# Values of two key steps in one group, with four probability buffers

## The chip, the cores and the metric

One core of one Trainium2 chip. The metric is the device time of one execution of the whole program, in microseconds (us). A run's profile is one execution; its span is the time from its first to its last instruction.

## The reference, cut to what matters

Attention over 4 sequences of 1024 tokens, width 256, 16 heads of 16 elements, then a layer norm, a mixture of 16 experts with two chosen, and a second layer norm. The change lies in the attention:

```python
q = rope(jnp.transpose(q, (0, 2, 1, 3)), Lc)
k = rope(jnp.transpose(k, (0, 2, 1, 3)), Lc)
att = jnp.einsum('bhqd,bhkd->bhqk', q, k) * scale
att = jax.nn.softmax(att, axis=-1)
out = jnp.einsum('bhqk,bhkd->bhqd', att, v)
x = _layernorm(x + out @ w_proj)
x = _layernorm(x + ffn(x))
```

## The kernel before

The attention runs in 16 units: a unit is one sequence and four heads. A unit has 16 steps; step s holds one key tile of 128 keys (s mod 8) against one half of the queries (512, s div 8), for the four heads.

Four products per head and step matter here, on TensorE in program order, each from its own function:

- `scores` (L292 to L300): keys times queries, bf16, the negated row maximum as two extra rows, into one of three PSUM banks `scores_ps`. Called S here. It waits until the exponential three products before has read its bank.
- `rowmax_scores` (L278 to L290): the same scores, for a unit 12 steps ahead (`LEAD`), turned so that queries lie on partitions, into one of three banks `rowmax_ps`. Called M here. It waits until the reduction three products before has read its bank.
- `values` (L302 to L314): probabilities times values, f32, four heads side by side in four column strips of 32 of the array, all accumulating in `acc_ps`. Called V here. An f32 product is two instructions (half passes), so a step's V is 8 half passes.

VectorE reduces each M to its row maximum (L466). ScalarE takes the exponential of each S into `probs` (L431), of which there are two buffers, by step parity; before the first head of a step it waits for the V of two steps before.

The unit's code (`unit`, L316 on for TensorE) runs steps 3 to 18, where 16 to 18 are steps 0 to 2 of the next unit. In each step TensorE issues S, M four times in turn, then V of the step before. So V of step 7 stands behind the products of step 8, and V of step 15 behind those of step 16. Behind V come, in some steps, other products: projections of queries and keys for the unit after next (steps 3 and 6, L255), projection of values (step 9, L263), transposition of the negated maxima (steps 5 and 13, L269, a small one), transposition of the accumulated output (steps 11 and 18, L275).

ScalarE, beside the exponentials, copies projections and casts their high part (behind steps 4, 7 and 10; L397, L403, L409) and copies the accumulator (steps 8 and 16; L414). VectorE, beside the reductions, splits the maxima (steps 3 and 11, L472 to L479), shuffles for the rotary embedding (steps 5 and 8, L460), copies the turned maxima (steps 5 and 13, L487) and normalises (steps 11 and 18, L493, L496). GpSimd does the rotary embedding and the split in three bf16 parts for the unit after next (L550 to L561). SP issues the DMAs that write these parts, place the maxima and load the stacks.

Two units are the body of a hardware loop that runs seven times (units 0 to 13). Unit 14 projects nothing more, and in unit 15 there are no M from step 4 on. An opening part ahead of the loop takes the maxima of unit 0.

Of the kernel before, what the change touches and what calls it, by code (L numbers as in the profile page):

```python
# [6 lines left out]
P = 128  # L7
B, L, D, HEADS, HD = 4, 1024, 256, 16, 16
T = B * L
EXPERTS, F = 16, 128  # L10
EPS = 1e-5

HG = 4
# [3 lines left out]
HALF = 512  # L17
STEPS = KT * (L // HALF)
BANKS = 3
EXP_COUNT = 2  # L20

LEAD = 12
# [7 lines left out]
VW = 32  # L30
# [29 lines left out]
def attention(nc, x_t, w_units, cos_t, sin_t, eye, parts_dram, attn, load_weights):  # L60
# [5 lines left out]
    with ExitStack() as ctx:  # L66
# [23 lines left out]
        swapped = sb("swapped", [P, 2, HALF])  # L90
        term_c = sb("term_c", [P, HALF])
        term_s = sb("term_s", [P, HALF])
        second_c = sb("second_c", [P, HALF])
        second_s = sb("second_s", [P, HALF])
        roped = sb("roped", [P, 2, HALF])
        rest = sb("rest", [P, HALF])
        part = [sb(f"part{n}", [P, 2, HALF], BF16) for n in range(PARTS)]
# [1 line left out]
        v_sb = [sb(f"v_sb{p}", [P, KT, HG, VW]) for p in range(2)]  # L99
        q_st = [sb(f"q_st{p}", [ROWS + M_ROWS, 2, HG, HALF], BF16) for p in range(2)]  # L100
        k_st = [sb(f"k_st{p}", [ROWS + M_ROWS, HG, L], BF16) for p in range(2)]
        probs = [sb(f"probs{p}", [P, HG, HALF]) for p in range(2)]
        halfmax = sb("halfmax", [P, 4, HG, 2])
        negmax = sb("negmax", [P, HG, 4])
        negmax_parts = sb("negmax_parts", [P, M_ROWS, HG, 4], BF16)
# [143 lines left out]
        def _(pe):  # L249
# [51 lines left out]

            def values(v, par, s, first=False):  # L302

                step = v * STEPS + s
                pe.wait_ge(probs_ready, v * (STEPS * HG * EXP_COUNT) + (s * HG + HG) * EXP_COUNT)
                if s == 0:
                    pe.wait_ge(v_placed, v + 1)
                if s % KT == 0 and not first:
                    pe.wait_ge(acc_copied, v * 2 + s // KT)
                for g in range(HG):  # L310
                    last = nc.tensor.matmul(acc_ps[g * VW:(g + 1) * VW, :], v_sb[par][:, s % KT, g, :],  # L311
                                            probs[s % 2][:, g, :], start=(s % KT == 0), stop=(s % KT == KT - 1),
                                            skip_group_check=True)
                last.then_inc(pv_done, 1)  # L314

            def unit(u, par, this, next_, after):  # L316
                opening = not this
                if opening:

                    pe.wait_ge(v_copied, 1)  # L320
                    project_qk(1, 0, 0)
                    pe.wait_ge(raw_copied, 3)
                    project_qk(1, 0, 1)
                    pe.wait_ge(raw_copied, 4)
                    project_v(1)
                    pe.wait_ge(consts, 3 * 16)
                    pe.wait_ge(ones_set, 3)
                for s in range(CUT, STEPS + CUT):
                    v, vpar, vs, exists = step_of(u, par, s, this, next_)
                    w, wpar, ws, more = maxima_of(u, par, s, this, next_)  # L330
                    at_start = opening and s == STEPS

                    for g in range(HG):
                        if exists:
                            scores(v, vpar, vs, g, first=at_start)
                        if more:
                            rowmax_scores(w, wpar, ws, g, first=opening)
                    if this and s == STEPS:
                        values(u, par, STEPS - 1)
                    elif exists and vs > 0:  # L340
                        values(v, vpar, vs - 1, first=opening)

                    if s == CUT and this and after:
                        pe.wait_ge(out_done, u * 2 + 1)
                        project_qk(u + 2, pair_of(u, par), 0)
                    if s == CUT + 2 and this:
                        if after:
                            pe.wait_ge(raw_copied, u * 2 + 5)
                        else:
                            pe.wait_ge(out_done, u * 2 + 1)  # L350
                        turn_negmax(u, 1)
                    if s == CUT + 3 and this and after:
                        pe.wait_ge(negmax_copied, u * 2 + 2)
                        project_qk(u + 2, pair_of(u, par), 1)
                    if s == CUT + 6 and this and after:
                        pe.wait_ge(raw_copied, u * 2 + 6)
                        project_v(u + 2)
                    if s == 11 and this:
                        if after:
                            pe.wait_ge(v_copied, u + 3)  # L360
                        else:
                            pe.wait_ge(negmax_copied, u * 2 + 2)
                        turn_out(u, 0)
                    if s == 13 and next_:
                        if this:
                            pe.wait_ge(out_done, u * 2 + 2)
                        else:
                            pe.wait_ge(v_copied, u + 3)
                        turn_negmax(u + 1, 0)
                    if s == STEPS + 2 and this:  # L370
                        if next_:
                            pe.wait_ge(negmax_copied, u * 2 + 3)
                        else:
                            pe.wait_ge(out_done, u * 2 + 2)
                        turn_out(u, 1)
                if opening:
                    pe.wait_ge(negmax_copied, 1)
# [13 lines left out]
        def _(act):  # L391
# [24 lines left out]
            def unit(u, par, this, next_, after):  # L416
# [6 lines left out]
                for s in range(CUT, STEPS + CUT):  # L423
                    v, vpar, vs, exists = step_of(u, par, s, this, next_)
                    if exists:
                        step = v * STEPS + vs
                        for g in range(HG):
                            act.wait_ge(scores_ready, step * HG + (g + 1))
                            if g == 0 and (this or vs > 1):
                                act.wait_ge(pv_done, step - 1)  # L430
                            nc.scalar.activation(probs[vs % 2][:, g, :], scores_ps[(vs * HG + g) % BANKS][:, :], ACT.Exp,  # L431
                                                 scale=SCALE).then_inc(probs_ready, EXP_COUNT)
                    if s == CUT + 1 and this and after:
                        copy_raw(u + 2, 0)
                    if s == CUT + 4 and this and after:
                        copy_raw(u + 2, 1)
                        part_hi(u + 2, 0)
                    if s == 8 and this:
                        copy_acc(u, 0)
                    if s == CUT + 7 and this and after:  # L440
                        copy_v(u + 2)
                        part_hi(u + 2, 1)
                    if s == STEPS and this:
                        copy_acc(u, 1)
# [10 lines left out]
        def _(dve):  # L455
# [72 lines left out]
            swap(0, 0)  # L528
            swap(0, 1)

            nc.vector.tensor_tensor(second_c[:, :], raw[:, 1, :], cos_sb[:, HALF:], ALU.mult).then_inc(second_step, 1)
            dve.wait_ge(swap_done, 2)
            nc.vector.tensor_tensor(second_s[:, :], swapped[:, 1, :], sin_sb[:, HALF:], ALU.mult).then_inc(second_step, 1)
            dve.wait_ge(second_step, 2)
            nc.vector.tensor_tensor(roped[:, 1, :], second_c[:, :], second_s[:, :], ALU.add).then_inc(second_roped, 1)
            dve.wait_ge(second_hi, 1)
            nc.vector.tensor_tensor(second_c[:, :], roped[:, 1, :], part[0][:, 1, :], ALU.subtract).then_inc(second_step, 1)
            nc.vector.tensor_tensor(part[1][:, 1, :], roped[:, 1, :], part[0][:, 1, :], ALU.subtract).then_inc(second_step, 1)
            dve.wait_ge(second_step, 4)
            nc.vector.tensor_tensor(part[2][:, 1, :], second_c[:, :], part[1][:, 1, :], ALU.subtract).then_inc(second_lo, 1)  # L540
            nc.vector.memset(k_st[1][ROWS:ROWS + M_ROWS, :, :], 1.0).then_inc(ones_set, 1)
            units(dve, unit)

# [766 lines left out]
def transformer_block(nc, x, x_t, w_units, w_proj, gate_w, bias, shared_gate, shared_up, shared_down, gate_up, down,  # L1310
# [7 lines left out]
    with ExitStack() as ctx:  # L1318
# [4 lines left out]
            return ctx.enter_context(nc.semaphore(name))  # L1323

        router = sb("router", [P, TILES * EXPERTS])
        chosen = sb("chosen", [P, 2, TILES, EXPERTS])
        gains = sb("gains", [P, 2 * TILES])
        slots = sb("slots", [P, PICKS], U32)
        fetch_ids = sb("fetch_ids", [P, ROUTED_TILES], U32)
        tile_weights = sb("tile_weights", [1, ROUTED_TILES], I32)  # L1330
        bias_sb = sb("bias_sb", [P, EXPERTS])
        before_sb = sb("before_sb", [P, P])
        falling = sb("falling", [P, EXPERTS])
        restart = sb("restart", [P, EXPERTS, TILES])
        tile_no = sb("tile_no", [P, ROUTED_TILES])
        weights = sb("weights", [P, (EXPERTS + 1) * W_ROW])
        weights_loaded = sem("weights_loaded")
        constants_loaded = sem("constants_loaded")
# [21 lines left out]
        attn_held = ExitStack()  # L1360
        attn = attn_held.enter_context(nc.sbuf_tensor("attn", [P, UNITS * KT * HG * HD], F32))
        attention(nc, x_t, w_units, cos_t, sin_t, eye, parts_dram, attn, load_weights)
        x1 = sb("x1", [P, TILES * D], side="right")
        x1_t = sb("x1_t", [P, TILES * D], side="right")
        norm_router(nc, x, w_proj, gate_w, eye, attn, rows_dram, router, x1, x1_t, x1_stored, load_constants)
# [63 lines left out]
```

## Time and profile before

| | us |
|---|---|
| median of three runs (lowest, highest) | 1399.5 (1396.39, 1404.37) |
| the profiled execution | 1396.91 |
| its span | 1395.0 |
| TensorE busy in the span | 1165.9 |
| VectorE busy | 922.0 |
| ScalarE busy | 672.8 |
| GpSimd busy | 420.4 |

An engine is busy while one of its instructions runs; instructions of one engine can overlap, so that a count times a mean duration can exceed the busy time. What an engine waited for before an instruction stands in brackets with the one that ended the wait.

### The profile page before, as it was taken

To read this page: it belongs to the slowest core of one execution; us is meant where nothing else is said; L and a number is where in the kernel's file an instruction comes from. 1 tells how busy PE (TensorE), PEld (TensorE's weight loads), DVE (VectorE), ACT (ScalarE), POOL (GpSimd) and SP (SyncE) were. 2 spreads that over 40 slices of the span, in tenths; PEclk is the share of its full clock that TensorE was granted. 3 is DMA by queue.
4 is the path that set the end of the run, shared out by engine and by line. 5 is a ranking of instruction groups with operands and counts; after the bars stand their busy time and mean duration, and the time that the engine had idled before them with its cause. 6 is when DMAs were issued, how large, how long until landed. Compare 5 with 4: busy or idle time off the path is not lost. (4 is left out here: it accounts for less than half of the span.)

```text
span 1395.0 us, 23805 instructions
## 1 busy us (share of the span) xinstructions
PE 1165.9 (84%) x6194; PEld 530.8 (38%) x6195; DVE 922.0 (66%) x1743; ACT 672.8 (48%) x1291; POOL 420.4 (30%) x391
## 2 busy tenths in 40 slices
PE   5599989989999998999899899999798839998000
PEld 3023323333332332333233233332496528887000
DVE  4588777877877777687687678783276654444344
ACT  1046656665665666566566567677332202222012
POOL 4313314133141331413224042100121435551775
PEclk9579999999999999999999999999898959999555
DMA  2532240331404124033240403504450015554344
GB/s 93 107 46 49 39 94 17 58 86 23 70 21 84 44 41 93 12 63 78 28 74 14 91 29 46 104 2 138 136 152 31 1 36 146 152 151 118 93 137 134
DMA packets 67754, 102.12 MB, mean 73 GB/s; under 512 B 10592, under 2 KB 57312, under 8 KB 64608
## 3 DMA queue, kind: packets, MB, share of 16 engines
q1 hardware_dynamic: 60768, 82.48, 25.9%
q0 software_dynamic: 6912, 18.88, 5.2%
q14 instruction: 55, 0.45, 0.1%
q8 instruction: 19, 0.31, 0.1%
HBM read 69.61 MB, written 31.46 MB: 72 GB/s over the span
## 5 line engine op out<-in xcount | busy, mean ns | idle before, releaser
L466 DVE TENSOR_REDUCE halfmax<-rowmax_ps 128x1 f32<-128x512 f32 x1024 | 635.3, 682 | 208.5 <-PE rowmax_ps L288 207.9
L431 ACT ACTIVATE probs<-scores_ps 128x512 f32<-128x512 f32 x1024 | 531.4, 608 | 347.5 <-PE scores_ps L299 326.6
L288 PE MATMUL rowmax_ps<-k_st,q_st 96*128 96x512 bf16 x1024 | 403.2, 395 | 33.6 <-DMA q_st<-parts_dram 17.5
L299 PE MATMUL scores_ps<-q_st,k_st 98*128 98x512 bf16 x1024 | 390.8, 385 | 29.8 <-ACT probs L431 19.2
L311 PE MATMUL acc_ps<-probs,v_sb 128*32 128x512 f32 x2048 | 278.0, 615 | 0.1
L299 PEld LDWEIGHTS scores_ps<-q_st,k_st 98*128 98x128 bf16 x1024 | 100.0, 98 | 293.8 <-ACT probs L431 171.8
L288 PEld LDWEIGHTS rowmax_ps<-k_st,q_st 96*128 96x128 bf16 x1024 | 100.7, 98 | 170.3 <-DVE halfmax L466 77.2
L550 POOL TENSOR_TENSOR term_c<-raw,cos_sb 128x512 f32<-128x512 f32 x31 | 39.4, 1269 | 308.2 <-DVE swapped L460 308.2
L1080 POOL DMA_INDIRECT rows<-rows_dram,fetch_ids x80 | 75.8, 948 | 74.2 <-PE rows_t_ps L1105 40.6
L1116 PE MATMUL gate_up_ps<-weights,rows_t 128*128 x320 | 79.1, 391 | 4.5 <-issue 4.5
L255 PE MATMUL misc_ps<-xt_sb,w_sb 128*128 128x512 f32 x128 | 72.4, 693 | 11.2 <-DMA xt_sb<-in_x_t 7.3
L566 POOL COPY v_sb<-v_raw 128x512 f32<-128x512 f32 x16 | 9.7, 609 | 222.8 <-PE acc_ps L311 222.8
L558 POOL TENSOR_TENSOR rest<-roped,part 128x512 f32<-128x512 f32 x31 | 35.9, 1157 | 127.6 <-ACT part L409 127.6
L311 PEld LDWEIGHTS acc_ps<-probs,v_sb 128*32 128x32 f32 x2048 | 40.5, 108 | 87.4 <-ACT probs L431 76.3
L1247 POOL DMA_INDIRECT routed<-out_dram,slots x64 | 63.6, 995 | 20.7 <-issue 18.6
L1149 ACT ACTIVATE gate<-gate_up_ps 128x256 f32<-128x256 f32 x40 | 15.4, 384 | 102.7 <-PE gate_up_ps L1116 102.7
L1116 PEld LDWEIGHTS gate_up_ps<-weights,rows_t 128*128 128x128 f32 x320 | 59.5, 196 | 13.6 <-issue 6.8
L263 PEld LDWEIGHTS misc_ps<-w_sb,xt_sb 128*128 128x128 f32 x512 | 58.4, 192 | 15.5 <-issue 11.7
L1172 DVE TENSOR_TENSOR hidden<-gate_up_ps,gate 128x256 f32<-128x256 f32 x40 | 17.0, 425 | 68.3 <-ACT gate L1149 68.3
L263 PE MATMUL misc_ps<-w_sb,xt_sb 128*128 128x64 f32 x512 | 60.6, 276 | 1.4 <-ACT raw L397 1.4
L1296 ACT ACTIVATE normed<-total_g,shift_g,rstd_g 128x256 f32<-128x256 f32 x32 | 16.6, 588 | 86.2 <-DVE shift_g L1279 86.2
L255 PEld LDWEIGHTS misc_ps<-xt_sb,w_sb 128*128 128x128 f32 x128 | 24.6, 214 | 59.0 <-issue 54.7
(145 smaller groups left out, 1017.7 us busy)
## 6 DMA issues: line engine op xcount, KB each, us to landing
parts_dram<-part SPq DMA_DIRECT2D x192, 64.0 KB
k_st<-parts_dram SPq DMA_DIRECT2D x96, 128.0 KB, 4.6
q_st<-parts_dram SPq DMA_DIRECT2D x96, 128.0 KB, 7.6
out_dram<-result SPq DMA_DIRECT2D x40, 256.0 KB, 2.2
xt_sb<-in_x_t SPq DMA_DIRECT2D x9, 1024.0 KB, 6.4
weights<-in_gate_up SPq DMA_DIRECT2D x2, 2048.0 KB, 10.1
x_q<-in_x SPq DMA_DIRECT2D x8, 512.0 KB, 5.0
rows_dram<-x SPq DMA_DIRECT2D x8, 512.0 KB, 3.1
```

The costliest lines, as they stand in the source:

```text
L255: last = nc.tensor.matmul(misc_ps[:, :], w_sb[:, c, 0:2 * HG * HD], xt_sb[:, c, h * HALF:(h + 1) * HALF], start=(c == 0), stop=(c == 1))
L263: last = nc.tensor.matmul(misc_ps[:, t * HG * HD:(t + 1) * HG * HD], xt_sb[:, c, t * P:(t + 1) * P], w_sb[:, c, 2 * HG * HD:3 * HG * HD], ...
L288: nc.tensor.matmul(rowmax_ps[r % BANKS][:, :], q_st[par][0:ROWS, qt // 4, g, qt % 4 * P:(qt % 4 + 1) * P], k_st[par][0:ROWS, g, kh * HALF: ...
L299: nc.tensor.matmul(scores_ps[i % BANKS][:, :], k_st[par][:, g, s % KT * P:(s % KT + 1) * P], q_st[par][:, s // KT, g, :], start=True, stop ...
L311: last = nc.tensor.matmul(acc_ps[g * VW:(g + 1) * VW, :], v_sb[par][:, s % KT, g, :], probs[s % 2][:, g, :], start=(s % KT == 0), stop=(s ...
L431: nc.scalar.activation(probs[vs % 2][:, g, :], scores_ps[(vs * HG + g) % BANKS][:, :], ACT.Exp, scale=SCALE).then_inc(probs_ready, EXP_COUNT)
L466: nc.vector.tensor_reduce(halfmax[:, qt % 4, g, kh:kh + 1], rowmax_ps[r % BANKS][:, :], AX.X, ALU.max, negate=True).then_inc(rowmax_read, 1)
L550: nc.gpsimd.tensor_tensor(term_c[:, :], raw[:, h, :], cos_sb[:, lo:hi], ALU.mult).then_inc(terms_done, 1)
L558: nc.gpsimd.tensor_tensor(rest[:, :], roped[:, h, :], part[0][:, h, :], ALU.subtract).then_inc(mid_done, 1)
L1080: nc.gpsimd.indirect_dma_start(rows[j % (2 * DEEP)][:, :], None, rows_dram, bass.IndirectOffsetOnAxis(fetch_ids[:, j:j + 1], 0)).then_inc( ...
L1116: last = nc.tensor.matmul(gate_up_ps[n][:, t, :], rows_t[n][:, (2 * t + c) * P:(2 * t + c + 1) * P], weights[:, bass.ds(at[t] + c * 2 * F, ...
L1247: nc.gpsimd.indirect_dma_start(routed[q % DEEP][:, k, t, :], None, out_dram, bass.IndirectOffsetOnAxis(slots[:, at:at + 1], 0)).then_inc(f ...
```

## The change

`values` is called behind every second step and does the products of two steps, s and s+1, in one group: 16 half passes with no other product between them. It waits for the exponentials of both steps. There are four buffers `probs` in place of two, and the exponentials wait for the V of three steps before. To make room, the scratch tiles `second_c` and `second_s`, used only ahead of the loop, lie in the fourth buffer, and some tiles of the later stages are allocated behind the attention.

```diff
+PROBS = 4
-        second_c = sb("second_c", [P, HALF])
-        second_s = sb("second_s", [P, HALF])
-        probs = [sb(f"probs{p}", [P, HG, HALF]) for p in range(2)]
+        probs = [sb(f"probs{p}", [P, HG, HALF]) for p in range(PROBS)]
+        second_c, second_s = probs[PROBS - 1][:, 0, :], probs[PROBS - 1][:, 1, :]
...
             def values(v, par, s, first=False):
 
-                step = v * STEPS + s
-                pe.wait_ge(probs_ready, v * (STEPS * HG * EXP_COUNT) + (s * HG + HG) * EXP_COUNT)
+                pe.wait_ge(probs_ready, v * (STEPS * HG * EXP_COUNT) + (s * HG + 2 * HG) * EXP_COUNT)
                 if s == 0:
                     pe.wait_ge(v_placed, v + 1)
                 if s % KT == 0 and not first:
                     pe.wait_ge(acc_copied, v * 2 + s // KT)
-                for g in range(HG):
-                    last = nc.tensor.matmul(acc_ps[g * VW:(g + 1) * VW, :], v_sb[par][:, s % KT, g, :],
-                                            probs[s % 2][:, g, :], start=(s % KT == 0), stop=(s % KT == KT - 1),
-                                            skip_group_check=True)
-                last.then_inc(pv_done, 1)
+                for t in range(s, s + 2):
+                    for g in range(HG):
+                        last = nc.tensor.matmul(acc_ps[g * VW:(g + 1) * VW, :], v_sb[par][:, t % KT, g, :],
+                                                probs[t % PROBS][:, g, :], start=(t % KT == 0), stop=(t % KT == KT - 1),
+                                                skip_group_check=True)
+                    last.then_inc(pv_done, 1)
...
                     if this and s == STEPS:
-                        values(u, par, STEPS - 1)
-                    elif exists and vs > 0:
-                        values(v, vpar, vs - 1, first=opening)
+                        values(u, par, STEPS - 2)
+                    elif exists and vs > 0 and vs % 2 == 0:
+                        values(v, vpar, vs - 2, first=opening)
...
-                            if g == 0 and (this or vs > 1):
-                                act.wait_ge(pv_done, step - 1)
-                            nc.scalar.activation(probs[vs % 2][:, g, :], scores_ps[(vs * HG + g) % BANKS][:, :], ACT.Exp,
+                            if g == 0 and (this or vs > 3):
+                                act.wait_ge(pv_done, step - 2)
+                            nc.scalar.activation(probs[vs % PROBS][:, g, :], scores_ps[(vs * HG + g) % BANKS][:, :], ACT.Exp,
```

## Rows read from the trace of the kernel before

**Rows 1.** The page's costliest groups: busy us, mean ns, idle before, releaser

```profile
L466 DVE TENSOR_REDUCE halfmax<-rowmax_ps 128x1 f32<-128x512 f32 x1024 | 635.3, 682 | 208.5 <-PE rowmax_ps L288 207.9
...
L311 PE MATMUL acc_ps<-probs,v_sb 128*32 128x512 f32 x2048 | 278.0, 615 | 0.1
```

**Rows 2.** Stage windows: length, busy us and count by engine, clock, DMA

```profile
85.00:955.00 870.00, 828.43 (x4593) 298.30 (x4593) 668.98 (x1207) 547.68 (x1070) 209.40 (x182) 0.98 0.27 51
985.00:1395.00 410.00, 256.93 (x1310) 207.79 (x1306) 202.41 (x455) 89.01 (x155) 185.40 (x181) 0.80 0.36 105
```

**Rows 3.** Timeline of TensorE, a plain step; start, duration, line, names, count

```profile
539.59 1.06 PE L311 MATMUL acc_ps<-probs,v_sb 128*32 128x512 f32 x8
540.59 0.39 PE L299 MATMUL scores_ps<-q_st,k_st 98*128 98x512 bf16 x1
540.82 0.38 PE L288 MATMUL rowmax_ps<-k_st,q_st 96*128 96x512 bf16 x1
...
542.13 0.38 PE L288 MATMUL rowmax_ps<-k_st,q_st 96*128 96x512 bf16 x1
542.44 1.07 PE L311 MATMUL acc_ps<-probs,v_sb 128*32 128x512 f32 x8
543.44 0.39 PE L299 MATMUL scores_ps<-q_st,k_st 98*128 98x512 bf16 x1
```

**Rows 4.** Timeline of TensorE, two steps of the last unit

```profile
978.84 1.06 PE L311 MATMUL acc_ps<-probs,v_sb 128*32 128x512 f32 x8
...
979.29 0.61 PE L311 MATMUL acc_ps<-probs,v_sb 128*32 128x512 f32 x4
979.83 0.82 PE L299 MATMUL scores_ps<-q_st,k_st 98*128 98x512 bf16 x3
980.96 0.39 PE L299 MATMUL scores_ps<-q_st,k_st 98*128 98x512 bf16 x1 [0.31 <-ACT probs L431]
981.28 1.07 PE L311 MATMUL acc_ps<-probs,v_sb 128*32 128x512 f32 x8
```

**Rows 5.** Timeline of VectorE, the same plain step

```profile
541.24 2.48 DVE L466 TENSOR_REDUCE halfmax<-rowmax_ps 128x1 f32<-128x512 f32 x4 [0.36 <-PE rowmax_ps L288]
```

**Rows 6.** Timeline of ScalarE, the same plain step

```profile
541.15 2.07 ACT L431 ACTIVATE probs<-scores_ps 128x512 f32<-128x512 f32 x4 [0.86 <-PE scores_ps L299]
```

**Rows 7.** Timeline of TensorE, the small transposition behind the values of 503.73

```profile
504.61 0.22 PE L269 MATMUL misc_ps<-eye_b,negmax_parts 128*32 128x128 bf16 x1
504.76 0.39 PE L299 MATMUL scores_ps<-q_st,k_st 98*128 98x512 bf16 x1
```

**Rows 8.** Timeline of VectorE, behind the reductions of step 5

```profile
504.93 0.72 DVE L460 STREAM_SHUFFLE swapped<-raw 128x512 f32<-128x512 f32 x1
...
505.68 2.46 DVE L466 TENSOR_REDUCE halfmax<-rowmax_ps 128x1 f32<-128x512 f32 x4
```

**Rows 9.** Timeline of ScalarE, behind the exponentials of step 7

```profile
511.93 0.62 ACT L397 COPY raw<-misc_ps 128x512 f32<-128x512 f32 x1
...
512.92 2.11 ACT L431 ACTIVATE probs<-scores_ps 128x512 f32<-128x512 f32 x4
```

**Rows 10.** Timeline of VectorE, from the reductions of step 11 to those of 12

```profile
527.74 1.15 DVE L472 TENSOR_TENSOR negmax<-halfmax 128x16 f32<-128x16 f32 x1
...
529.96 2.47 DVE L466 TENSOR_REDUCE halfmax<-rowmax_ps 128x1 f32<-128x512 f32 x4
```

**Rows 11.** Timeline of TensorE at that time, the last M of step 12

```profile
530.70 0.39 PE L288 MATMUL rowmax_ps<-k_st,q_st 96*128 96x512 bf16 x1 [1.10 <-DVE halfmax L466]
```

**Rows 12.** Timeline of GpSimd at that time

```profile
527.69 1.16 POOL L561 TENSOR_TENSOR part<-rest,part 128x512 bf16<-128x512 f32 x1
```

**Rows 13.** The small operation of VectorE by its line; ns min/median/max

```profile
L472 DVE TENSOR_TENSOR negmax<-halfmax x32: 184/189/1153, 70.4 to 955.2; 128x16 f32<-128x16 f32 x32
```

**Rows 14.** Timeline of ScalarE where the loop returns

```profile
555.24 2.06 ACT L431 ACTIVATE probs<-scores_ps 128x512 f32<-128x512 f32 x4 [6.38 <-issue]
```

**Rows 15.** Timeline of TensorE where the loop returns

```profile
555.89 0.61 PE L299 MATMUL scores_ps<-q_st,k_st 98*128 98x512 bf16 x1 [4.76 <-ACT probs L431]
```

More of the change, by code:

```diff
@@ L529, in _ @@
             swap(0, 1)
-            nc.vector.tensor_tensor(second_c[:, :], raw[:, 1, :], cos_sb[:, HALF:], ALU.mult).then_inc(second_step, 1)
+            nc.vector.tensor_tensor(second_c, raw[:, 1, :], cos_sb[:, HALF:], ALU.mult).then_inc(second_step, 1)
             dve.wait_ge(swap_done, 2)
-            nc.vector.tensor_tensor(second_s[:, :], swapped[:, 1, :], sin_sb[:, HALF:], ALU.mult).then_inc(second_step, 1)
+            nc.vector.tensor_tensor(second_s, swapped[:, 1, :], sin_sb[:, HALF:], ALU.mult).then_inc(second_step, 1)
             dve.wait_ge(second_step, 2)
-            nc.vector.tensor_tensor(roped[:, 1, :], second_c[:, :], second_s[:, :], ALU.add).then_inc(second_roped, 1)
+            nc.vector.tensor_tensor(roped[:, 1, :], second_c, second_s, ALU.add).then_inc(second_roped, 1)
             dve.wait_ge(second_hi, 1)
-            nc.vector.tensor_tensor(second_c[:, :], roped[:, 1, :], part[0][:, 1, :], ALU.subtract).then_inc(second_step, 1)
+            nc.vector.tensor_tensor(second_c, roped[:, 1, :], part[0][:, 1, :], ALU.subtract).then_inc(second_step, 1)
             nc.vector.tensor_tensor(part[1][:, 1, :], roped[:, 1, :], part[0][:, 1, :], ALU.subtract).then_inc(second_step, 1)
             dve.wait_ge(second_step, 4)
-            nc.vector.tensor_tensor(part[2][:, 1, :], second_c[:, :], part[1][:, 1, :], ALU.subtract).then_inc(second_lo, 1)
+            nc.vector.tensor_tensor(part[2][:, 1, :], second_c, part[1][:, 1, :], ALU.subtract).then_inc(second_lo, 1)
             nc.vector.memset(k_st[1][ROWS:ROWS + M_ROWS, :, :], 1.0).then_inc(ones_set, 1)
@@ L1325, in transformer_block @@
         router = sb("router", [P, TILES * EXPERTS])
-        chosen = sb("chosen", [P, 2, TILES, EXPERTS])
         gains = sb("gains", [P, 2 * TILES])
@@ L1330, in transformer_block @@
         tile_weights = sb("tile_weights", [1, ROUTED_TILES], I32)
[L1331 to L1335, printed above, removed]
         weights = sb("weights", [P, (EXPERTS + 1) * W_ROW])
@@ L1362, in transformer_block @@
         attention(nc, x_t, w_units, cos_t, sin_t, eye, parts_dram, attn, load_weights)
+        chosen = sb("chosen", [P, 2, TILES, EXPERTS], side="right")
+        bias_sb = sb("bias_sb", [P, EXPERTS], side="right")
+        before_sb = sb("before_sb", [P, P], side="right")
+        falling = sb("falling", [P, EXPERTS], side="right")
+        restart = sb("restart", [P, EXPERTS, TILES], side="right")
+        tile_no = sb("tile_no", [P, ROUTED_TILES], side="right")
         x1 = sb("x1", [P, TILES * D], side="right")
```

## The prediction

> **What bounds the kernel now.** I read the profile from the outside in. The stage windows come first [rows 2]: from 85 to 955 us the attention loop runs, TensorE is busy in 828 of 870 us at a granted clock of 0.98 (that is the 2.4 GHz level), VectorE in 669, ScalarE in 548. The 410 us after 985 are projection, router, experts and output; the change doesn't touch them. The page's groups [rows 1] give the size of two streams of the loop: 1024 row-maximum reductions and 2048 half passes of the values, 8 half passes to 4 reductions a step; as many exponentials stand beside the reductions.
>
> Then one plain step on TensorE [rows 3]. It is 2.85 us from one values group to the next (539.59 to 542.44). The 8 bf16 products start every 0.218 us ((542.13 - 540.82) / 6), the first pair 0.23 apart, so 1.54 from the first S (scores) to the last M (row maximum). From the last M to the values V it is 0.31, so 0.09 more than to another bf16 product. V to the next S is 1.00. Inside V the second four half passes start 0.45 after the first four (978.84, 979.29), and the next S 0.54 after those [rows 4], again 0.09 more than another half pass would. So a step pays 0.18 us for going into the values and out. No start in this step is late: TensorE sets the pace.
>
> The others follow closely. VectorE takes four reductions in 2.48 us, one of 0.68 and three intervals of 0.60, and is idle for 0.36 [rows 5]. ScalarE takes four exponentials in 2.07, an interval of 0.48 [rows 6]. A reduction starts 0.42 after its M (540.82, 541.24), an exponential 0.56 after its S (540.59, 541.15). Products come in S, M pairs every 0.437, faster than VectorE reduces, and there are three banks each: M number k waits for reduction k-3. What lets VectorE catch up is the V of each step.
>
> **The change part by part.** It merges two V and puts them after the even step. The odd step has none. The arithmetic, the half passes and the exponentials stay.
>
> Gain. Per pair one entry and exit fewer: -0.18. If all else kept pace, 128 pairs give -24 us. The step between the merged groups isn't in the trace of before: I take 0.45, the inner one; it can't be under 0.43 by much, and at worst it costs what an exit and entry cost today (then the gain is 0).
>
> *The Trainium skill, TensorEngine Tiling (Array Packing), section Key Properties, says that a change of the tiling mode drains TensorE. The 0.09 on each side agrees [rows 3, 4]. By that rule alone the sum would be the -24 us.*
>
> Cost. An odd step and the even one behind it are now 16 products in a row. From the first S, M k starts at 0.23 + 0.437k. Reduction j starts at 0.65 + 0.60j, so its bank is free at 0.65 + 0.60j + 0.68 + 0.05 (the last an estimate for the signal). M 7 needs reduction 4: 3.78 against 3.29, late by **0.49**. During the doubled V VectorE drains three banks (1.9 us) and then idles: its catching up is spent in the wrong place. A plain pair is 5.51 + 0.49 = 6.00 against 5.69: **+0.3**, of which nothing is hidden.
>
> *The same page, section PSUM Bottleneck, says that tiling makes TensorE faster but not the emptying of PSUM; here it is the reductions that empty it, and rows 3 and 5 show them 0.36 us a step from being the limit.*
>
> The eight pairs of a unit, each by -0.18 and its lateness:
> - Steps 3, 4: a projection lies between, VectorE catches up: -0.15. Steps 9, 10, the same: -0.15.
> - 5, 6: the small transposition behind step 5 gives little air, and off its V it pays an entry and exit of its own (0.2, from V to it to S [rows 7]). VectorE's shuffle and copy push the next reductions back by 0.75 [rows 8]: reduction 4 starts at 3.79 and frees at 4.52, M 7 is due at 3.54. Late by 0.98, 0.1 of which is there now: +0.9.
> - 7, 8: ScalarE has a copy and a cast behind step 7 (0.99 [rows 9]). Exponential 4 starts at 0.56 + 4 x 0.48 + 0.99 = 3.47 and frees its bank at 4.1; S 7 is due at 3.07. Late by 1.0: +0.8. Today the V behind step 7 covers this.
> - 11, 12: split and normalisation put 2.22 us between two reductions [rows 10], and the last M of step 12 waits 1.10 for it [rows 11]; as a product starts 0.16 before the one in front ends (0.38 long, 0.22 apart), it is 1.26 late. 1.15 of the 2.22 is one small operation that lasts until GpSimd's last split ends (528.89 against 527.69 + 1.16 [rows 10, 12]); its median is 0.19 [rows 13]. After the change step 11 begins 0.9 later behind the cast that starts GpSimd (two more inner starts in the V of step 10), so I keep some 0.25 of the overlap: 2.22 - 0.96 + 0.25 = 1.5. Reduction 3 of step 11 ends at 0.65 + 1.80 + 0.68 = 3.13, so that M starts at 3.13 + 1.5 + 0.73 = 5.4; it is due at 3.8, the V of step 11 being gone. Late by 1.55 against 1.26: +0.1. If the overlap stays, +0.9.
> - 13, 14: 0.2 for the transposition, M 7 late by 0.36: +0.4.
> - 15, 16 and 17, 18 (step 17 on are steps 1, 2 of the next unit): plain, +0.3 each.
>
> The sum is +2.5 per unit; 14 units with projections: **+35**. Unit 14 has none: five plain pairs, two of 0.4, and 11, 12 at 1.0 (no overlap to lose, and the V that hides the normalisation gone): +3.3. In the last unit's 12 steps without maxima S 3 already waits for the exponential, 2.44 a step [rows 4]. Doubled: S 7 at 0.56 + 4 x 0.48 + 0.66 = 3.14, V at 3.46, three inner starts (1.36), 0.54 out: 5.36 against 4.89, six times: +2.8. The last group waits for the last exponential with both steps still to do: +0.7. The opening has one plain pair: +0.3. (The bounds of these small terms are nothing and twice their size.)
>
> One term goes back. Where the two-unit loop returns, ScalarE loses 6.38 us to no cause but issue and TensorE stands 4.76 [rows 14, 15]; six returns, not all that long. The doubled V in front covers about 0.9 more of each: -5.5. The clock's fall behind it (V takes 1.9 there) I leave as it is.
>
> Together 35 + 3.3 + 2.8 + 0.7 + 0.3 - 5.5 = **+36.6**. The span is 1395.0, the profiled execution 1396.9, 2.6 under the median of the three runs. So 1433.5; I say **1434**.
>
> The waits that the change adds: V waits for one more step's exponentials, already there since S 3 needs later ones than it does; the copies of the accumulator wait for a V that ends 0.9 later, but so does the next S. ScalarE's wait for the V of three steps back is met by a group that TensorE issues ahead of the S it also waits for. The row of negated maxima placed by SP's queue has as long as now (5.9 us from step 13's transposition to step 16, 5.7 now). The moved buffers cost nothing: the two scratch tiles that share the fourth probability buffer are used before it is.
>
> **The rivals.**
> - *TensorE sets the pace still* (the rule of the drained mode): -24 us, 1373. For it: TensorE's 828 of 870 us. Against: reductions at 0.60 against 0.437 and three banks. It decides if reductions came at 0.48 or less, since then M 7 is on time. 0.08.
> - *They cancel*: lateness half of what I work out, some +1.2 per unit from half of which more is hidden at the loop's return: 1391 to 1404. 0.07.
> - *The overlap with GpSimd stays*: +0.8 in 14 units, 1445. The operation's end on GpSimd's end is for it, the shifted start against it. 0.15.
> - *Merged groups save nothing*, each paying its entry and exit as now: the change then doesn't do what it says, +24 us, 1457. Against it: the inner step of 0.45. 0.08.
>
> **How the numbers follow.** My forecast has 0.62. Its own errors: 0.1 us in a pair's lateness is 1.6 us per 16 units and pair, so some 13 for all eight; 1418 to 1447. With the rivals on the slow side the range is 1412 to 1458, which leaves out the faster ones. Half a per cent is 7 us, about what a measurement of this kernel can tell from no change. Faster 0.08, within 0.07, slower 0.85.
>
> **What would show it.** Values groups of 16 half passes of some 1.96 us; M of the even steps waiting for reductions in the plain pairs by 0.1 to 0.2 each; the longest S wait in step 8, ended by an exponential; TensorE's idle time before scores and row maxima up by over 40 us, VectorE's idle share up in the V and none in the 16 products. The small operation at step 11 at about 0.4 us. It would be wrong if the M of the plain pairs start on time, or if the inner step between merged groups is 0.6.

## The result, and the profile after

The changed kernel takes 1425.45 us (median of four runs, 1423.02 to 1429.0) against 1398.72 in the runs beside it: the ratio is 1.0187, with a 95% interval of 1.0149 to 1.0225. It is slower by 26.7 us, where 1434 was forecast from 1396.9. The profiled execution has a span of 1423.4 us against 1395.0.

The page's busy times and groups of the kernel after, which answer to [rows 1]:

```profile
PE 1166.3 (82%) x6194; PEld 551.9 (39%) x6195; DVE 906.3 (64%) x1743; ACT 671.1 (47%) x1291; POOL 420.0 (30%) x391
...
L466 DVE TENSOR_REDUCE halfmax<-rowmax_ps 128x1 f32<-128x512 f32 x1024 | 632.4, 681 | 236.8 <-PE rowmax_ps L288 234.8
L431 ACT ACTIVATE probs<-scores_ps 128x512 f32<-128x512 f32 x1024 | 526.9, 611 | 350.9 <-PE scores_ps L299 262.6
...
L311 PE MATMUL acc_ps<-probs,v_sb 128*32 128x512 f32 x2048 | 246.3, 598 | 1.1 <-ACT probs L431 1.1
```

TensorE has the work of before, and is as long busy; the values' 2048 half passes now cover 246.3 us in place of 278.0, since the tail of a step's last half passes lies under the first ones of the next step. The stage windows of after, which answer to [rows 2]:

```profile
85.00:984.00 899.00, 828.71 (x4614) 316.61 (x4612) 656.70 (x1213) 550.99 (x1078) 209.40 (x182) 0.99 0.26 50
1014.00:1423.40 409.40, 257.39 (x1310) 207.76 (x1302) 202.22 (x455) 88.91 (x155) 184.99 (x181) 0.80 0.37 105
```

Everything lies in the attention. TensorE is busy for as long as before (828.7 us) in a stage longer by 29, at nearly the same granted clock (0.99, before 0.98); the stage behind it takes what it took.

What TensorE's instructions waited for in the attention (total us, times, longest), before:

```profile
PE scores_ps L299 <- ACT probs L431: 15.4, 6, 4.8
PE rowmax_ps L288 <- DVE halfmax L466: 15.3, 14, 1.1
PE scores_ps L299 <- DMA q_st<-negmax_t: 10.5, 4, 4.3
```

and after:

```profile
PE scores_ps L299 <- ACT probs L431: 35.0, 34, 3.4
PE rowmax_ps L288 <- DVE halfmax L466: 31.9, 30, 1.4
PE scores_ps L299 <- DMA q_st<-negmax_t: 1.4, 1, 1.4
```

Waits for exponentials and for reductions have both doubled in time and more than doubled in number, and a third, for the transfer of negated maxima ahead of step 16, has nearly gone. These rows count only stretches in which nothing ran on TensorE; a late start under the tail of the product in front doesn't show in them. So two of the signs that were forecast didn't come: the idle time before scores and row maxima rose by 27 us and not by over 40, and the longest wait of a score in a regular unit is in step 16 (0.68), not in step 8 (0.51 and 0.64). The table reads the starts of the scores off TensorE's timeline instead: the time of each pair of steps, in a unit without disturbance (steps 7 and 8 of the kernel after differ between the two units of the loop's body).

| steps | before | after | change | forecast |
|---|---|---|---|---|
| 3, 4 | 7.65 | 7.36 | -0.29 | -0.15 |
| 5, 6 | 7.66 | 8.52 | +0.86 | +0.9 |
| 7, 8 | 5.68 | 6.47 and 6.60 | +0.85 | +0.8 |
| 9, 10 | 9.35 | 9.02 | -0.33 | -0.15 |
| 11, 12 | 7.44 | 7.44 | 0 | +0.1 |
| 13, 14 | 5.73 | 6.08 | +0.35 | +0.4 |
| 15, 16 | 5.69 | 6.30 | +0.61 | +0.3 |
| 17, 18 | 6.22 | 6.45 | +0.23 | +0.3 |
| a unit | 55.4 | 57.6 and 57.8 | +2.3 | +2.5 |

A plain pair in full is steps 7 and 8 of unit 14 (5.69 before, 5.96 after). TensorE's timeline of after, the answer to [rows 3]: start, duration, line, names, count.

```profile
938.67 1.92 PE L311 MATMUL acc_ps<-probs,v_sb 128*32 128x512 f32 x16
940.53 0.39 PE L299 MATMUL scores_ps<-q_st,k_st 98*128 98x512 bf16 x1
...
942.29 0.38 PE L299 MATMUL scores_ps<-q_st,k_st 98*128 98x512 bf16 x1
942.52 0.39 PE L288 MATMUL rowmax_ps<-k_st,q_st 96*128 96x512 bf16 x1
942.75 0.38 PE L299 MATMUL scores_ps<-q_st,k_st 98*128 98x512 bf16 x1
943.12 0.39 PE L288 MATMUL rowmax_ps<-k_st,q_st 96*128 96x512 bf16 x1
943.35 0.38 PE L299 MATMUL scores_ps<-q_st,k_st 98*128 98x512 bf16 x1
943.72 0.39 PE L288 MATMUL rowmax_ps<-k_st,q_st 96*128 96x512 bf16 x1
943.94 0.38 PE L299 MATMUL scores_ps<-q_st,k_st 98*128 98x512 bf16 x1
944.32 0.39 PE L288 MATMUL rowmax_ps<-k_st,q_st 96*128 96x512 bf16 x1
944.64 0.64 PE L311 MATMUL acc_ps<-probs,v_sb 128*32 128x512 f32 x4
```

The odd step begins at 940.53; its products keep their 0.22. From 942.52 on the row-maximum products stand 0.60 apart (942.52, 943.12, 943.72, 944.32), the interval of the reductions [rows 5], and the last begins at 3.79 after the first score, where 3.78 was worked out. The scores between them stay in line behind them. None of it shows as idle time of TensorE.

Steps 5 and 6, on TensorE and on VectorE:

```profile
517.06 0.23 PE L269 MATMUL misc_ps<-eye_b,negmax_parts 128*32 128x128 bf16 x1
...
518.63 0.38 PE L299 MATMUL scores_ps<-q_st,k_st 98*128 98x512 bf16 x1
519.74 0.39 PE L288 MATMUL rowmax_ps<-k_st,q_st 96*128 96x512 bf16 x1 [0.73 <-DVE halfmax L466]
520.06 1.93 PE L311 MATMUL acc_ps<-probs,v_sb 128*32 128x512 f32 x16
```

```profile
518.27 0.72 DVE L460 STREAM_SHUFFLE swapped<-raw 128x512 f32<-128x512 f32 x1
...
519.01 2.46 DVE L466 TENSOR_REDUCE halfmax<-rowmax_ps 128x1 f32<-128x512 f32 x4
```

The shuffle at 518.27 and the copy push the reductions of step 6 to 519.01; the last row-maximum product starts 1.11 behind its score, 0.9 late. Steps 7 and 8, on TensorE and on ScalarE, the answer to [rows 9]:

```profile
526.91 0.39 PE L288 MATMUL rowmax_ps<-k_st,q_st 96*128 96x512 bf16 x1
527.94 0.39 PE L299 MATMUL scores_ps<-q_st,k_st 98*128 98x512 bf16 x1 [0.64 <-ACT probs L431]
528.16 0.38 PE L288 MATMUL rowmax_ps<-k_st,q_st 96*128 96x512 bf16 x1
```

```profile
526.29 0.58 ACT L397 COPY raw<-misc_ps 128x512 f32<-128x512 f32 x1
526.75 0.63 ACT L409 CAST part<-roped 128x512 bf16<-128x512 f32 x1
527.27 2.07 ACT L431 ACTIVATE probs<-scores_ps 128x512 f32<-128x512 f32 x4
```

Copy and cast stand between the exponentials; the first one of step 8 starts at 527.27, and the last score, due 0.23 behind the product of 526.91, starts at 527.94. Steps 15 to 16:

```profile
554.41 0.38 PE L288 MATMUL rowmax_ps<-k_st,q_st 96*128 96x512 bf16 x1
555.47 0.39 PE L299 MATMUL scores_ps<-q_st,k_st 98*128 98x512 bf16 x1 [0.68 <-ACT probs L431]
```

This wait was not forecast, at least not in this form: the first score of step 16 is 0.84 late, released by an exponential. The small operation of VectorE at step 11 (ns, min/median/max), the answer to [rows 13]:

```profile
L472 DVE TENSOR_TENSOR negmax<-halfmax x32: 183/189/291, 73.3 to 981.9; 128x16 f32<-128x16 f32 x32
```

It never takes more than 0.29 us now: the overlap with GpSimd has gone.

### The profile page after: what moved, and what is told of

Read it like the earlier page. It is cut to its first block and busy times, and to the rows that moved or that the text cites. A ratio compares the mean times of both kernels' runs of the same rounds, so it can differ in the third digit from the quotient of the medians.

```text
span 1423.4 us, 23826 instructions
## 1 busy us (share of the span) xinstructions
PE 1166.3 (82%) x6194; PEld 551.9 (39%) x6195; DVE 906.3 (64%) x1743; ACT 671.1 (47%) x1291; POOL 420.0 (30%) x391
## 5 line engine op out<-in xcount | busy, mean ns | idle before, releaser
L311 PE MATMUL acc_ps<-probs,v_sb 128*32 128x512 f32 x2048 | 246.3, 598 | 1.1 <-ACT probs L431 1.1
L311 PEld LDWEIGHTS acc_ps<-probs,v_sb 128*32 128x32 f32 x2048 | 53.5, 109 | 114.6 <-issue 83.6
L263 PEld LDWEIGHTS misc_ps<-w_sb,xt_sb 128*128 128x128 f32 x512 | 62.8, 201 | 4.9 <-ACT raw L397 3.8
```

Of the source, the lines that this page charges most:

```text
L263: last = nc.tensor.matmul(misc_ps[:, t * HG * HD:(t + 1) * HG * HD], xt_sb[:, c, t * P:(t + 1) * P], w_sb[:, c, 2 * HG * HD:3 * HG * HD], ...
```

## The experiments

**The theory**: grouping itself saves, and the loss is where the values used to give reductions and exponentials time to catch up. **Rivals**: the buffers and addresses cost; a group of 16 half passes costs by itself; VectorE's total is what counts.

**Single values, four buffers.**

```diff
-                for t in range(s, s + 2):
+                for t in range(s, s + n):
...
-                    elif exists and vs > 0 and vs % 2 == 0:
-                        values(v, vpar, vs - 2, first=opening)
+                    elif exists and vs > 0:
+                        values(v, vpar, vs - 1, first=opening)
```

> The changed kernel with the values after every step again, 8 half passes at a time; the four buffers, the exponentials' wait and the moved tiles stay. Theory (the place of the doubled values makes reductions and exponentials late): all of the loss is gone, 1395 to 1402 us, and a unit takes 55.4 us again. Rival (the buffers, their addresses or the other wait cost it): stays near 1425.

1393.08 us, 0.9935 of before (0.9911 to 0.9959). In every other unit each pair is that of before within 0.01; in the units between (1, 3 and so on) steps 7, 8 take 0.06 to 0.08 more and steps 17, 18 0.14 to 0.20, some 1.4 us in all, whose cause isn't known. Buffers, addresses and the other wait are not the cause of the loss. That it is a little faster than before isn't explained by the regular steps: in its profile the scores start at 76.9 us and the irregular waits are 35.1, against 79.3 and 39.6. Whether that is the kernel or the execution stays open.

**Grouped where a projection lies between.**

```diff
+PAIRED = (4, 10)
-                    elif exists and vs > 0 and vs % 2 == 0:
-                        values(v, vpar, vs - 2, first=opening)
+                    elif exists and vs in PAIRED:
+                        values(v, vpar, vs - 2, 2, first=opening)
+                    elif exists and vs > 0 and vs + 1 not in PAIRED:
+                        values(v, vpar, vs - 1, first=opening)
```

> Only the values of steps 2 and 3 (behind step 4) and of 8 and 9 (behind step 10) are grouped, where a projection lies between the two steps; the other twelve steps have single values. Theory: the loss belongs to the pairs in which 16 products run on end, the other two pairs gain 0.3 each; 14 units by 0.6 is 8.7 us, some 1 to 2 us for each of six loop returns on top: 1382 to 1391 us, faster than before. Rival (each group of 16 half passes costs, wherever it stands): two of eight groups, so 1404 to 1407.

1372.88 us, 0.9775 of before (0.9745 to 0.9805): faster than both kernels, and more than expected. Steps 3, 4 take 7.36 and 9, 10 take 9.02, as forecast; but 11, 12 take 6.58 in place of 7.44. A group of 16 half passes isn't dear by itself. The run with single values and the same four buffers is the closest one to compare with: 20.2 us less than that, where 14 times 1.48 (0.29, 0.33 and 0.86) is 20.7. Of these only 0.62 a unit, 8.7 us, are what grouping saves on TensorE.

**Only steps 8 and 9 grouped**, to see whose work the 0.86 is (`PAIRED = (10,)`).

> Only the values of steps 8 and 9 are grouped, behind step 10. Theory: steps 9 and 10 gain 0.33 us, and steps 11 and 12 fall from 7.44 to 6.6 since the later step 11 no longer meets GpSimd's last split (the small operation at 0.19 us and not 1.15); steps 3 and 4 stay at 7.65. 14 units by 1.17 is 16 us: 1379 to 1386. Rival (steps 11 and 12 gain through something that the pair behind step 4 did): they stay at 7.4, 1391 to 1396.

1384.33 us, 0.989 (0.9862 to 0.9919). Steps 3, 4 at 7.65, steps 9, 10 at 9.02, steps 11, 12 at 6.58: 14 times 1.19 is 16.7 us, where the medians differ by 17.8 (its four runs lie between 1377.81 and 1390.12, so that the pairs say more than the total). The small operation (line 475 there):

```profile
L475 DVE TENSOR_TENSOR negmax<-halfmax x32: 184/189/289, 67.8 to 934.0; 128x16 f32<-128x16 f32 x32
```

The longer values of step 10 put step 11 behind GpSimd's last split. In the fully changed kernel the same saving is there, but it only pays for the values missing behind step 11.

**Half the columns for both engines, after and before.** The maxima and the probabilities of the other half are left out.

```diff
-    nc.vector.tensor_reduce(halfmax[:, qt % 4, g, kh:kh + 1], rowmax_ps[r % BANKS][:, :], AX.X, ALU.max,
+    nc.vector.tensor_reduce(halfmax[:, qt % 4, g, kh:kh + 1], rowmax_ps[r % BANKS][:, 0:HALF // 2], AX.X, ALU.max,
...
-    nc.scalar.activation(probs[vs % PROBS][:, g, :], scores_ps[(vs * HG + g) % BANKS][:, :], ACT.Exp,
+    nc.scalar.activation(probs[vs % PROBS][:, g, 0:HALF // 2], scores_ps[(vs * HG + g) % BANKS][:, 0:HALF // 2], ACT.Exp,
```

> The changed kernel with the row-maximum reductions and the exponentials over the first 256 of their 512 columns (the rest of the maxima and probabilities is left out), TensorE's work unchanged. To be read against the same edit on the kernel before. Theory: with both engines far from their limit nothing is late behind 16 products, and grouping gives what TensorE saves, 0.18 to 0.25 us by 128 pairs: 15 to 35 us under the other. Rival (a group costs TensorE itself): above the other by 15 to 30 us.

> The kernel before with the same halves of reductions and exponentials left out. Theory: little faster than before, since only the last row-maximum product of step 12 (1.26 us late in each unit) and the last unit wait for these engines: 1375 to 1390 us. Rival (reductions or exponentials set the pace of the kernel before already): under 1350.

1360.91 and 1376.69 us. The 15.8 us look like the forecast but don't decide: the two profiles differ by 13.1, and some 13 of that are irregular waits (39 us against 53), while the regular unit takes 54.1 on average against 54.0. The pairs decide. Plain ones (unit 14, steps 7 to 10) take 5.45 against 5.69: there grouping gives 0.24, where it costs 0.27 with whole columns. Steps 3, 4, 9, 10, 17 and 18 gain as well, 0.24 to 0.33. My expectation that nothing would be late was wrong: 7, 8 (5.90 to 6.18 against 5.68), 11, 12 (6.81 against 6.42) and 15, 16 (5.94 against 5.69) stay behind. What TensorE waited for, with halves, after:

```profile
PE scores_ps L299 <- ACT probs L431: 27.1, 30, 4.0
PE rowmax_ps L288 <- DVE halfmax L466: 10.7, 14, 0.9
```

and before:

```profile
PE scores_ps L299 <- DMA q_st<-negmax_t: 31.2, 7, 7.1
PE scores_ps L299 <- ACT probs L431: 3.7, 5, 2.6
```

Before, the view has no row maximum that waits for a reduction (0.08 us is the longest such gap in the loop); after, 14 still do (the last one of step 12, behind the normalisation, which has lost its values), and 30 scores wait for exponentials. So a queue's order counts even where the engine has time to spare.

**Half the columns for the reductions alone.**

> The changed kernel with the row-maximum reductions over the first 256 of 512 columns (the rest of the maxima is left out), the exponentials whole. Theory: what was late through VectorE goes and what was late through ScalarE stays: a plain pair 5.5 us (unit 14, steps 7 and 8: 5.96 now), steps 5 and 6 at 7.6 (8.52 now), steps 7 and 8 of the other units still 6.4 or more, steps 15 and 16 still 6.3. Rival (VectorE is behind all of it): the last two fall to 5.7 as well.

One run, 1387.12 us. Unit 14's steps 7, 8 take 5.48, steps 5, 6 take 7.53; steps 7, 8 of the other units stay at 6.47 to 6.60 and 15, 16 at 6.30. What was ascribed to VectorE goes, what was ascribed to ScalarE stays.

**ScalarE's copy and cast moved behind step 8.**

```diff
-                    if s == CUT + 4 and this and after:
-                        copy_raw(u + 2, 1)
-                        part_hi(u + 2, 0)
                     if s == 8 and this:
                         copy_acc(u, 0)
+                    if s == CUT + 5 and this and after:
+                        copy_raw(u + 2, 1)
+                        part_hi(u + 2, 0)
```

> The changed kernel with ScalarE's copy of the second projection and the cast of the first half moved from behind step 7 to behind step 8, where the doubled values stand. Theory (in steps 7 and 8 scores are late because these 0.99 us delay the exponentials with no values to cover them): steps 7 and 8 take 6.0 us in place of 6.5 to 6.6, all others as in the changed kernel; 14 times 0.5 is 7 us, so about 1418. Rival (the reductions limit these steps as well): 6.4 or more.

Steps 7, 8 fall to 5.95 as expected, yet the kernel takes 1445.29 us, 1.0317 of before (1.0253 to 1.038). The delay went one step on: the copy of the accumulator, which waits for the doubled values, and then copy and cast stand ahead of the exponentials of step 9, and steps 9, 10 take 10.22 in place of 9.02. In four of 14 units of the profiled execution, the slowest of the six (1453.18), they take 15.1. TensorE there, and its windows (length, busy and count by engine, clock, DMA):

```profile
549.55 0.38 PE L288 MATMUL rowmax_ps<-k_st,q_st 96*128 96x512 bf16 x1
550.81 0.39 PE L299 MATMUL scores_ps<-q_st,k_st 98*128 98x512 bf16 x1 [0.88 <-ACT probs L431]
551.22 0.39 PE L288 MATMUL rowmax_ps<-k_st,q_st 96*128 96x512 bf16 x1
551.45 5.14 PE L263 MATMUL misc_ps<-w_sb,xt_sb 128*128 128x64 f32 x32
556.38 0.63 PE L299 MATMUL scores_ps<-q_st,k_st 98*128 98x512 bf16 x1
```

```profile
540.00:545.00 5.00, 5.00 (x23) 1.75 (x15) 2.10 (x5) 2.02 (x4) 1.60 (x2) 1.00 0.00 0
545.00:552.00 7.00, 6.10 (x36) 2.27 (x35) 5.15 (x11) 5.45 (x12) 1.67 (x2) 1.00 0.00 1
552.00:564.00 12.00, 12.00 (x55) 6.27 (x54) 3.72 (x6) 3.60 (x7) 8.04 (x8) 0.57 0.11 33
```

TensorE stands 0.88 for an exponential, does the small products of the value projection, and from about 554 on runs at the lower of its two levels: scores 0.63 long, a window at 0.57.

**Transposition, shuffle and copy moved behind step 4.**

```diff
-                    if s == CUT + 2 and this:
+                    if s == CUT + 1 and this:
...
                         turn_negmax(u, 1)
...
-                    if s == CUT + 2 and this and after:
+                    if s == CUT + 1 and this and after:
                         swap(u + 2, 0)
-                    if s == CUT + 2 and this:
+                    if s == CUT + 1 and this:
                         copy_negmax(u, 1)
```

> The changed kernel with the small transposition, VectorE's shuffle and its copy of the turned maxima moved from behind step 5 to behind step 4, where the doubled values stand. Theory (reductions of step 6 are late behind shuffle and copy, and the transposition pays an entry and exit): steps 5 and 6 take 7.9 to 8.0 us in place of 8.5, steps 3 and 4 stay at 7.3 to 7.5; about 1418. Rival (VectorE's total is what counts, wherever its work stands): 8.4 or more.

1410.89 us, 1.0106 of before (1.0074 to 1.0139). Steps 5, 6 fall from 8.52 to 7.78, steps 3, 4 stay at 7.40. TensorE at steps 4 to 6:

```profile
505.13 1.92 PE L311 MATMUL acc_ps<-probs,v_sb 128*32 128x512 f32 x16
506.87 0.22 PE L269 MATMUL misc_ps<-eye_b,negmax_parts 128*32 128x128 bf16 x1
507.02 0.39 PE L299 MATMUL scores_ps<-q_st,k_st 98*128 98x512 bf16 x1
...
511.13 1.92 PE L311 MATMUL acc_ps<-probs,v_sb 128*32 128x512 f32 x16
```

From 507.02 to the values at 511.13 it is 4.11 us, a stretch of 16 products with the plain lateness alone; VectorE is as long busy (909.2 us, 906.3 in the changed kernel). The three moved together, so what each of them is worth isn't shown.

**Another order of the score banks at a unit's end.**

```diff
-                nc.tensor.matmul(scores_ps[i % BANKS][:, :], ...
+                nc.tensor.matmul(scores_ps[bank_of(i)][:, :], ...
...
+        def bank_of(i):
+            return 1 if i == HG * STEPS - 1 else i % BANKS
+        def freed_by(i):
+            return {0: -3, 1: 0, 2: -1, HG * STEPS - 1: HG * STEPS - 2}.get(i, i - (BANKS - 1))
```

> The changed kernel with another order of the three score banks at the end of a unit: the last product of a unit uses bank 1, so that the first of the next unit waits for the exponential of four products before and not for the last one. Theory: steps 15 and 16 fall from 6.30 to 6.0 us, where three row-maximum products are late by 0.16 each in place of one score product by 0.84; 15 times 0.3 is 4 us. Rival (a transfer of the negated maxima ends that wait): stays at 6.3.

The score's wait and the exponential's read follow these two functions. Steps 15, 16 take 6.02 in 11 of 15 units; the other four take 6.1 to 7.1, with irregular waits. 1424.18 us, 1.0173 (1.0092 to 1.0254): the gain is inside the measurement's own width. The wait was the bank's.

**Both kernels a second time**, for what differs between executions.

> The kernel before, a second profile. The first scores started at 79.3 us before and at 82.3 after the change, though nothing ahead of them differs; and the irregular waits (loop returns and the transfer ahead of step 16) were 39.6 us before and 27.2 after. Theory: the 3 us at the opening belong to the execution and the irregular waits are less after the change: a start anywhere from 77 to 82 us, and again 35 to 45 us of irregular waits. Rival (the irregular waits differ as much from execution to execution): 27 or less, or 50 and more. The eight regular pairs of steps must repeat to 0.02 us.

> The changed kernel, a second profile, beside the one of the kernel before. Theory: a start of the scores from 77 to 82 us, regular pairs of 57.6 us a unit as in the first profile, irregular waits of 25 to 32 us. Rival: irregular waits of 35 us or more, so that the difference of the first two profiles was chance.

The regular pairs repeat to 0.01. The first scores start at 83.2 (before) and 80.8 (after), the other way round than the first time: those 3 us of the first comparison belonged to the execution. The irregular waits (what the 14 units take beyond regular ones) are 42.2 and 29.5, after 39.6 and 27.2. The rival that their difference was chance falls.

## Why the prediction was right or wrong

The direction, the main mechanism (reductions and exponentials late behind 16 products) and the range held; the sum was 8 to 10 us too large (36.6 against 26.7 in the medians, 28.4 in the profiles), and it came as near as that partly by luck: the largest error, 6.9 us in the irregular waits, stands against 3.0 us that the profiled execution began later by chance. By its steps:

- *Entry and exit, 0.18 a pair*: right, and a little small (128 times 0.18 is 23, not the 24 that stands there). The inner start between merged groups is 0.43 rather than 0.45, and a projection directly behind a row-maximum product starts without an entry into the column strips' mode: steps 3, 4 and 9, 10 gain 0.3, not 0.15. With halved columns a plain pair gains 0.24. The drain that the Trainium skill states (TensorEngine Tiling (Array Packing), Key Properties) is in these rows; by itself it would have made the kernel faster, and in the kernel with two groups it did, by 0.3 a pair.
- *Plain pair late by 0.49*: right (3.79 against 3.78; 5.96 against 6.00). Reductions at half width take it away.
- *Steps 5, 6 and 7, 8*: right in size; moving what stands behind steps 5 and 7 took away 0.74 and 0.5 to 0.65 there, which leaves the plain lateness.
- *Steps 11, 12*: right that the overlap goes; the rival that it stays didn't happen. The small operation takes 0.29 at most, where 0.4 was forecast, and the last product of step 12 is late by 1.54 (1.38 of it idle), where 1.55 was.
- *Steps 15, 16*: this step failed in its mechanism. I took this for a plain pair and let a score wait for the exponential three before. But a unit has 64 scores on three banks and the next unit begins again at bank 0, which the last score has just used: the first score of step 16 waits for the last exponential of step 15. The values behind step 15 had covered it. 0.61 in place of 0.3, some 4 us in all; the bank order showed it.
- *Unit 14*: 3.7 against 3.3. *The last unit* was mis-sized: 1.3 up to its last score against 2.8, since its pairs take 5.26, not 5.36, and those of steps 3, 4 and 11, 12 got shorter by 0.1. *The tail* 0.9 against 0.7.
- *What goes back at the loop's return*: the term that was mis-sized most. I took 5.5 us off; the irregular waits fell by 12.4 and 12.7 in the two pairs of profiles, and not where I had put it. The waits at the returns themselves rose, from 24.2 us to 26.4 and from 10.1 to 29.5; the waits ahead of step 16 fell, from 14.9 to 0.7 and from 30.3 to nothing. In the kernel before, a unit whose step 16 waits for the transfer of the negated maxima has a shorter wait at the return behind it (unit 3 by 3.0 and then 3.4, unit 7 by none and then 7.6), so that the two share one loss. The transfer is late in the loop's second unit alone, in which SP's queue first loads the input of a later unit (`xt_sb`): there the second part of the maxima lands 0.3 to 0.9 us behind that load, in all four profiles. The load was issued 1.06 us ahead of the end of VectorE's copy of the maxima and landed 4.1 to 8.7 behind it, where step 16 is due at 5.25; after the change it is issued 1.85 ahead, behind the same projection of values, and lands at 3.2 to 5.7, where step 16 is due at 5.43. So the transfer has hardly more time than before, as was forecast; the load in front of it is what I had left out. DMA issue of the maxima (L211), before and after:

```profile
DMA to landing us min/median/max: 1.7/1.8/8.9
```

```profile
DMA to landing us min/median/max: 1.7/1.8/5.4
```

Why that load itself takes 5.2 to 9.8 us before and 5.05 to 7.5 after, and what else makes the sum smaller, stays open.

In 14 units +31.9 (forecast +35), unit 14 +3.7, the last unit up to its last score +1.3, behind it +0.4 (the tail's 0.9 less 0.5 in the stages that follow), the opening's steps +0.5 (-0.4 in the second pair of profiles), irregular -12.4, the execution's start +3.0: the 28.4 between the two spans.

## What to carry to other kernels

Where one engine sets the pace by a small margin, its own work is also the gap in which others empty their buffers: before gathering that work, lay the buffers' releases against the starts in the longer stretch, with the number of banks and the interval of the engine behind them, and look at what else stands in each queue there. Gathering pays where something else already separates the steps: two groups of eight kept, 1372.88 us, beat both versions, though 12 us of that came from an operation that no longer met GpSimd's. At the edge of a loop or unit, read the wait from the code, since a buffer count that doesn't divide the number of uses can make the first wait the longest, as it did here.

## What I had not expected of the hardware

- A pause of 0.88 us of TensorE ahead of the small value-projection products was followed by the lower clock in four of 14 units (steps 9, 10 at 15.1 us in place of 10.2), while the same pause in the other ten was not; what differs between them isn't shown.
- One VectorE operation of 0.19 us takes up to 1.15 while GpSimd runs its split, and a shift of 0.9 us of one against the other is worth 0.86 us a unit, 12 us of the kernel. The Trainium skill, SBUF — State Buffer, section Who interferes with whom, says that a VectorE instruction with two inputs in SBUF contends with a GpSimd instruction that reads SBUF, and that issue order decides which of the two blocks. The operation has two such inputs, and the trace agrees: it starts 0.05 us behind GpSimd's and ends at 528.89, GpSimd's at 528.85 [rows 10, 12].
- Pauses at a loop's return and late small transfers make up some 27 to 53 us of these kernels and differ between executions of the same kernel by 2 to 3, which is as much as several of the edits here.
